# Reordered heads and projections, fewer whole steps, and a tail on unnormalised rows in a graph layer kernel

## The chip, the cores and the metric

One core of a Trainium2 chip runs the kernel. The metric is the device time of one execution in microseconds; lower is better. The kernel before takes 191.84 us (median of 3 runs, 191.70 to 192.15).

## What is computed

One layer on 128 nodes of 768 features: a two-stage graph attention (8 heads, then one), a linear attention with 12 heads, and a small feed-forward network. All in float32:

```python
xn = _layernorm(x, axis=-1)
# graph attention: gat_layer(xn, W1, 8 heads of 768, concat) -> elu -> gat_layer(h, W2, 1 head)
#   h = (x @ W).reshape(n, H, C); alpha_s, alpha_d = sum(h * a_s), sum(h * a_d)
#   e = leaky_relu(alpha_s[src] + alpha_d[dst]); e = exp(e - max per dst)
#   out = segment_sum(h[src] * e / (sum per dst + 1e-16)) + b          (4096 edges)
# mix: qkv = x @ qkv_w.T + qkv_b; q_p, k_p = relu(q, k @ proj_mat.T / 16) + 1e-3
#   out = q_p (k_p^T v) / (q_p . sum k_p);  out @ proj_w.T + proj_b
x = x + gnn(xn) + mix(xn)
x = x + gelu(_layernorm(x) @ in_weight.T + in_bias) @ out_weight     # 48 hidden
```

## The kernel before

All 128 nodes sit in the 128 partitions (or, turned, in the columns). The work is a list of 120 steps (STEPS, L37): each multiplies a 128 x 128 block of a turned left side with 128 rows of a 768-column weight matrix, into a bank pair of PSUM (acc, alternating by group). Groups of six steps are the eight heads of the first attention, queries, keys and values, and the output projection; one group of 48 steps is the second attention's weight. The order of groups is GROUPS (L35): heads 0 to 2, q, k, v, heads 3 to 7, layer 2, out.

A step is split unless its number is in WHOLE (L52). A split step needs the weight block cut in two fp32r parts: ScalarE casts the high part (split_hi, L310), VectorE subtracts for the low part (split_lo, L476), and TensorE runs three passes of two products (step, L659). A whole step is one pass of full f32 products straight on the loaded block. ScalarE casts six steps ahead (LEAD_HI), VectorE subtracts five ahead (LEAD_LO); seven blocks of parts exist (PARTS).

Weights come in loads of three steps (40 loads) into a ring of four (RAW). SyncE issues a load when the three steps four loads back have been subtracted (or, whole, multiplied). The vectors of a head's scores come on the same queue behind the previous head's scores.

Every engine runs the same loop over steps and hangs the other work on step numbers: stages_at (L70) gives for a head the stages from take to hidden_lo at its last step plus HEAD_AT, BESIDE_AT or TAIL_AT; pairs_at (L89) the work on a pair of mix heads at PAIR_STARTS plus PAIR_AT. So the order on an engine is fixed by these tables. The dense matrix of edge counts comes from one-hot rows of sources and destinations (hot), 32 + 32 blocks of 128 x 128 bf16: POOL makes 16 of them (L298, L302), VectorE 48 (hot_rows, L456), and count_edges (L688) multiplies them at step 10.

At the start, x lands in two halves, VectorE takes its statistics, POOL the reciprocal root (L300), VectorE normalises, TensorE turns (turn_halves, L616) and ScalarE copies (L325). Bias rows of q, k, v and out are added by a product of a selector (pick) with row_parts at the opening of a group (L656). At the end, behind the last product of attention (L782), VectorE adds x (L597), takes statistics, POOL the root (L305), VectorE normalises (L453), TensorE turns, ScalarE copies (L430), TensorE multiplies with w_in (L793), ScalarE applies GELU (L433), TensorE multiplies with w_out (L798), VectorE adds (L605) and SyncE stores. keep_warm (L624) issues products whose result nobody reads: 13 at the start and 11 at the end.

Of the kernel before, what the change touches and what calls it, by code (L numbers as in the profile page):

```python
# [12 lines left out]
P = 128  # L13
# [20 lines left out]
QKV_AFTER = 3  # L34
# [17 lines left out]
WHOLE = (0, 1, 2, 3, 4, 7, 8, 9, 10, 12, 13, 15, 18, 22, 24, 28, 30, 36, 48, 58, 64, 65)  # L52
# [4 lines left out]
WARM_START, WARM_END = 13, 11  # L57
# [7 lines left out]
HEAD_AT = dict(zip(STAGES, (1, 2, 6, 6, 6, 7, 7, 8, 10, 9, 11, 12, 13, 14, 16, 19)))  # L65
# [28 lines left out]
def build_gps_layer(nc, x, src, dst, w1, w2, qkv, proj, vectors, b1, rows, pm, w_in, b_in, w_out, out):  # L94
    ctx = ExitStack()
    with ctx:  # L96
# [27 lines left out]
        qk = sb("qk", [P, D])  # L124
        count = sb("count", [P, P])
# [16 lines left out]
        w_out_sb = sb("w_out_sb", [HID, D])  # L142
        f_hid = sb("f_hid", [HID, P])
        ends = sb("ends", [P, 2, EC], I32)
        endf = sb("endf", [P, 2, EC])
# [7 lines left out]
        minus_half, eps, top, ntop, den, dene, rden = (columns[:, k:k + 1] for k in range(7))  # L153
# [3 lines left out]

        masked = weight = score
# [3 lines left out]
        hot = scratch[:, 0:2 * EC * P // 2].bitcast(BF16).rearrange("p (a c n) -> p a c n", a=2, c=EC)  # L162
# [38 lines left out]
        diag_ready, row_psum, score_ready = sem("diag_ready"), sem("row_psum"), sem("score_ready")  # L201
# [3 lines left out]
        agg_psum, y_ready, neg_ready, elu_exp_ready = sem("agg_psum"), sem("y_ready"), sem("neg_ready"), sem("elu_exp_ready")  # L205
# [636 lines left out]
```

## Time and profile before

| | profiled execution |
| --- | --- |
| its own time | 191.82 us |
| span of the core in the trace | 190.1 us |
| TensorE (PE) busy | 180.6 us, 95% |
| weight loads (PEld) | 160.6 us, 84% |
| VectorE (DVE) | 159.2 us, 84% |
| ScalarE (ACT) | 135.2 us, 71% |
| GpSimd (POOL) | 14.6 us, 8% |
| HBM read | 55.17 MB, 292 GB/s over the span |

In 40 slices of 4.75 us each, a digit being tenths of the slice:

```profile
PE   4899999999999999999999999999999999999963
DVE  1499979969877999999999999999999679988422
ACT  3061536799999964989999998896985497862420
DMA  6999999999889999999898878996889986900002
```

The busy share of TensorE is 9 in nearly all slices; the first two and the last two are lower. A share of busy time is an average: which engine sets the time of a stretch is read from the order of work in it.

### The profile page before, as it was taken

How to read it: one execution, taken by the hardware profiler on the slowest of the kernel's cores; microseconds unless marked ns; L12 is line 12 of the kernel's file. 1: busy time of each engine (PE TensorE's matmuls, PEld its weight loads, DVE VectorE, ACT ScalarE, POOL GpSimd, SP SyncE). 2: the span in 40 equal slices, each digit the busy share in tenths (PEclk: the TensorE clock that was granted, in tenths of full speed). 3: DMA queues.
4: the chain of work that ended last, by engine and by line, in shares of the span. 5: the costliest groups of instructions: out<-in, count | busy, mean ns of one | idle time of the engine just before them, and what ended most of it. 6: DMA issues, size and time to landing. Idle time of an engine off the chain costs nothing.

```text
span 190.1 us, 3035 instructions
## 1 busy us (share of the span) xinstructions
PE 180.6 (95%) x1057; PEld 160.6 (84%) x1057; DVE 159.2 (84%) x326; ACT 135.2 (71%) x241; POOL 14.6 (8%) x29
## 2 busy tenths in 40 slices
PE   4899999999999999999999999999999999999963
PEld 5757587878889889899897898889998999999741
DVE  1499979969877999999999999999999679988422
ACT  3061536799999964989999998896985497862420
POOL 3699000000000000000000000000000000000010
PEclk9999999999999999999999999999999999999997
DMA  6999999999889999999898878996889986900002
GB/s 192 369 421 357 386 406 400 340 391 335 254 257 311 301 406 414 351 353 367 320 346 328 296 278 268 393 292 219 333 292 409 332 300 234 394 3 0 0 0 83
DMA packets 18802, 55.75 MB, mean 293 GB/s; under 512 B 1450, under 2 KB 2218, under 8 KB 18788
## 3 DMA queue, kind: packets, MB, share of 16 engines
q1 hardware_dynamic: 18356, 55.34, 80.2%
q10 hardware_dynamic: 432, 0.23, 0.4%
q8 instruction: 8, 0.13, 0.3%
q14 instruction: 6, 0.05, 0.1%
HBM read 55.17 MB, written 0.39 MB: 292 GB/s over the span
## 4 chain that ended last, share of the span: by engine, by line
issue 85%; POOL 7%; DMA 3%; PE 2%; DVE 1%; ACT 0%; ACTq 0%; POOLq 0%
POOL scratch L302 6%; DMA ends<-in_dst_dram 3%; PE acc L798 1%; PE small L793 1%; POOLq L96 0%; POOL scratch L298 0%; DVE yt L605 0%; POOL rstd L300 0%; PE wk L621 0%; DVE hf L453 0%; ACT et L430 0%; ACTq L318 0%; ACTq L317 0%; ACT f_hid L433 0%; POOL endf L295 0%
## 5 line engine op out<-in xcount | busy, mean ns | idle before, releaser
L479 DVE TENSOR_TENSOR w_lo<-raw,w_hi 128x768 fp32r<-128x768 f32 x98 | 88.9, 952 | 4.9 <-ACT w_hi L315 4.8
L315 ACT CAST w_hi<-raw 128x768 fp32r<-128x768 f32 x98 | 78.7, 842 | 15.2 <-DMA raw<-in_w_dram 11.1
L684 PE MATMUL acc<-raw,xT 128*128 128x384 f32 x88 | 30.8, 487 | 0.2 <-ACT xT L325 0.2
L684 PE MATMUL acc<-w_hi,xT_hi 128*128 128x384 f32 x88 | 26.0, 376 | 0.0
L684 PE MATMUL acc<-w_hi,hid_hi 128*128 128x384 f32 x96 | 25.7, 349 | 0.0
L684 PE MATMUL acc<-w_hi,hid_lo 128*128 128x384 f32 x96 | 24.4, 335 | 0.0
L684 PE MATMUL acc<-w_lo,hid_hi 128*128 128x384 f32 x96 | 24.4, 335 | 0.0
L684 PEld LDWEIGHTS acc<-raw,xT 128*128 128x128 f32 x88 | 16.1, 191 | 8.4 <-ACT xT L325 0.4
L684 PE MATMUL acc<-w_hi,xT_lo 128*128 128x384 f32 x88 | 22.5, 335 | 0.0
L684 PE MATMUL acc<-w_lo,xT_hi 128*128 128x384 f32 x88 | 22.4, 336 | 0.0
L513 DVE CUSTOM_DVE_ANT_0 qk<-h,vecs 128x768 f32<-128x768 f32 x18 | 17.1, 952 | 0.8 <-ACT h L336 0.8
L684 PEld LDWEIGHTS acc<-w_hi,hid_hi 128*128 128x128 f32 x96 | 16.4, 189 | 1.3 <-issue 1.0
L684 PEld LDWEIGHTS acc<-w_hi,hid_lo 128*128 128x128 f32 x96 | 17.4, 188 | 0.0
L684 PEld LDWEIGHTS acc<-w_lo,hid_hi 128*128 128x128 f32 x96 | 17.3, 188 | 0.0
L684 PEld LDWEIGHTS acc<-w_hi,xT_hi 128*128 128x128 f32 x88 | 15.1, 190 | 2.6 <-issue 0.7
L684 PEld LDWEIGHTS acc<-w_hi,xT_lo 128*128 128x128 f32 x88 | 15.9, 188 | 0.0
L684 PEld LDWEIGHTS acc<-w_lo,xT_hi 128*128 128x128 f32 x88 | 15.9, 188 | 0.0
L365 ACT ACTIVATE yt<-wk,b_sb 128x128 f32<-128x128 f32 x48 | 13.3, 377 | 0.7 <-PE wk L719 0.7
L305 POOL TENSOR_TENSOR rstd<-vpe,columns 128x1 f32<-128x1 f32 x1 | 0.6, 574 | 161.8 <-DVE vpe L449 161.8
L719 PEld LDWEIGHTS wk<-attT,h 128*128 128x128 f32 x96 | 11.9, 191 | 0.5
L719 PE MATMUL wk<-attT,h 128*128 128x128 f32 x96 | 12.0, 275 | 0.0
L302 POOL TENSOR_SCALAR scratch<-column,endf 128x128 bf16<-128x128 bf16 x15 | 11.1, 758 | 0.0
(103 smaller groups left out, 216.0 us busy)
## 6 DMA issues: line engine op xcount, KB each, us to landing
raw<-in_w_dram SPq DMA_DIRECT2D x31, 1152.0 KB, 7.2
vecs<-in_vectors_dram SPq DMA_DIRECT2D x9, 768.0 KB, 5.8
raw<-in_qkv_dram SPq DMA_DIRECT2D x6, 1152.0 KB, 7.6
raw<-in_proj_dram SPq DMA_DIRECT2D x2, 1152.0 KB, 6.0
raw<-in_w_dram SPq DMA_DIRECT2D x3, 384.0 KB, 4.6
out_dram<-yt SPq DMA_DIRECT2D x2, 192.0 KB, 1.9
x_sb<-in_x_dram ACTq DMA_DIRECT2D x1, 192.0 KB, 3.2
x_sb<-in_x_dram SPq DMA_DIRECT2D x1, 192.0 KB, 3.0
```

Of the source, the lines that this page charges most:

```text
L302: last = nc.gpsimd.tensor_scalar(hot[:, 0, c, :], column[:, :], endf[:, 0, c:c + 1], None, ALU.is_equal)
L305: nc.gpsimd.tensor_tensor(rstd[:, :], vpe[:, :], minus_half[:, :], ALU.pow).then_inc(rstd_ready, 1)
L315: nc.scalar.copy(w_hi[:, n % PARTS, :], raw_of(s)).then_inc(hi_done, 1)
L365: last = nc.scalar.activation(yt[:, t * P:(t + 1) * P], block(wk, t), ACT.Identity, bias=b1_sb[:, c, t:t + 1], scale=1.0)
L479: nc.vector.tensor_tensor(w_lo[:, n % PARTS, :], raw_of(s), w_hi[:, n % PARTS, :].bitcast(F32), ALU.subtract).then_inc(lo_done, 1)
L513: return nc.vector.tensor_tensor_reduce(out=qk[:, :], in0=h[:, c % 2, :], in1=vecs[:, a, :], scale=1.0, scalar=0.0, op0=ALU.mult, op1=ALU.add,
L684: last = nc.tensor.matmul(bank[:, a, 0:HALF], left, right[:, a * HALF:(a + 1) * HALF], start=opens and k == 0, stop=closes and k == len(pa ...
L719: last = nc.tensor.matmul(block(wk, t), h[:, c % 2, cols], attT[:, :], start=True, stop=True)
L793: last = nc.tensor.matmul(small[0:HID, 0:P], w_in_sb[:, t, :], et[:, t * P:(t + 1) * P], start=(t == 0), stop=(t == TB - 1))
L798: last = nc.tensor.matmul(acc[1 - G_OUT % 2][:, a, 0:HALF], f_hid[:, :], w_out_sb[:, a * HALF:(a + 1) * HALF], start=True, stop=True)
```

## The change

- Order of groups: head 0, q, k, v, heads 1 to 7, layer 2, out. The stages of head 0 come six steps later, the pairs of the mix start at steps 27 to 59 instead of 41 to 92.
- 12 whole steps instead of 22.
- The one-hot rows are made on VectorE by eight operations of 8 x 128 elements each (hot_run), with two edges interleaved; none on POOL. The count is made behind step 4.
- Start: x lands as two halves of rows; the normalised x is turned in three pieces of 1, 2 and 3 blocks; POOL builds the selectors pick before the first root.
- Bias rows of q, k, v are added at the end of the group. The first two loads come step by step.
- Scores: no diagonal matrix, the score column is broadcast as stationary operand; the minimum of the negated scores replaces maximum and negation; the 1e-16 is the start of the sum. ELU by min(exp(y + 1 - 1), 1) and max with y + 1, one activation less per head; the 1 is taken off in the two halves of hid.
- End: the rows before normalisation are turned, beside the statistics. The feed-forward weights are centred (each column less its mean, CENTRE_AT = 100), and 1/spread multiplies the product's 48 x 128 result (rstd spread by a product). No keep_warm at the end. The output is cut at 512 of 768 columns.

The core of the diff:

```diff
-QKV_AFTER = 3
+QKV_AFTER = 1
...
-WHOLE = (0, 1, 2, 3, 4, 7, 8, 9, 10, 12, 13, 15, 18, 22, 24, 28, 30, 36, 48, 58, 64, 65)
+WHOLE = (0, 1, 2, 3, 4, 27, 33, 38, 43, 48, 53, 58)
...
-WARM_START, WARM_END = 13, 11
+WARM_START, WARM_END = 13, 0
...
-HEAD_AT = dict(zip(STAGES, (1, 2, 6, 6, 6, 7, 7, 8, 10, 9, 11, 12, 13, 14, 16, 19)))
+HEAD_AT = dict(zip(STAGES, (1, 8, 12, 12, 12, 13, 13, 14, 16, 15, 17, 18, 19, 20, 22, 25)))
...
-PAIR_STARTS = (41, 53, 65, 71, 78, 92)
+PAIR_STARTS = (27, 33, 41, 47, 53, 59)
...
-SRC_BY_POOL, SRC_BEFORE_RSTD = 16, 1
-HOT_BEFORE_LO, HOT_BEFORE_SPLITS, HOT_REST_AT = 10, 19, 2
-COUNT_AT, COUNTED_AT = 10, 11
-SMALLS_AFTER, VECS_AFTER, FIRST_VECS_AFTER = 3, 4, 2
-ROW_SPLIT_AT = 8
+FFN_LOADS_AT, CENTRE_AT = 28, 100
+OUT_PARTS = ((0, 512), (512, D))
+HOT_RUN, HOT_PAIR, SINGLE_LOADS = 8, 2, 2
+HOT_BEFORE_LO, HOT_BEHIND_LO = 3, 5
+PIECES = ((0, 1), (1, 3), (3, TB))
+COUNT_AT, COUNTED_AT = 4, 9
+SMALLS_AFTER, VECS_AFTER, FIRST_VECS_AFTER = 2, 4, 4
+ROW_SPLIT_AT, LOW_ROWS_AT = 4, 5
...
-            sp.dma_start(x_sb[:, 0:HALF], x[:, 0:HALF]).then_inc(x_landed, 16)
+            sp.dma_start(x_sb[0:P // 2, :], x[0:P // 2, :]).then_inc(x_landed, 16)
+            sp.dma_start(ends[:, 0, :], src).then_inc(edges_landed, 16)
...
+                if u == FFN_LOADS_AT:
+                    sp.wait_ge(ffn_clear, 2)
+                    for tile, where in ffn_arrays:
+                        sp.dma_start(tile, where).then_inc(ffn_landed, 16)
...
+            nc.gpsimd.memset(row_sb[:, :], 0.0).then_inc(rows_clear, 1)
+            nc.gpsimd.iota(column[:, :, :], [[1, P], [0, HOT_PAIR]], base=0, channel_multiplier=0,
+                           allow_small_or_imprecise_dtypes=True).then_inc(column_ready, 1)
+            pool.wait_ge(ident_ready, 1)
+            for r in range(4):
+                nc.gpsimd.tensor_scalar(pick[:, r, :], ones[:, :], ident[:, r:r + 1], ident[:, LOW + r:LOW + r + 1],
+                                        ALU.mult, ALU.add).then_inc(pick_ready, 1)
+            pool.wait_ge(pick_ready, 4)
+            nc.gpsimd.tensor_scalar(pick[:, 3, :], pick[:, 3, :].bitcast(F32), ident[:, ROWS - 1:ROWS],
+                                    ident[:, LOW + ROWS - 1:LOW + ROWS], ALU.add, ALU.add).then_inc(pick_ready, 1)
+            for n in range(2):
+                pool.wait_ge(var_ready, n + 1)
+                nc.gpsimd.tensor_tensor(rstd[:, :], vpe[:, :], minus_half[:, :], ALU.pow).then_inc(rstd_ready, 1)
+                if n == 0:
+                    nc.gpsimd.memset(w_out_sb[:, :], 0.0).then_inc(ffn_clear, 1)
+                    nc.gpsimd.memset(f_hid[:, :], 0.0).then_inc(ffn_clear, 1)
...
+            for k, (t0, t1) in enumerate(PIECES):
+                act.wait_ge(xT_psum, k + 1)
+                piece = small[:, 0:P] if k == 0 else wk[:, k - 1, 0:(t1 - t0) * P]
+                nc.scalar.copy(xT[:, t0:t1, :].rearrange("p t n -> p (t n)"), piece).then_inc(xT_f_ready, 1)
+            act.wait_ge(xT_f_ready, len(PIECES))
+            nc.scalar.copy(xT_hi[:, :, :], xT[:, :, :]).then_inc(xT_hi_ready, 1)
...
-                nc.scalar.activation(et[:, :], yt[:, :], ACT.Relu, scale=-1.0).then_inc(neg_ready, 1)
-                act.wait_ge(neg_ready, c + 1)
-                nc.scalar.activation(et[:, :], et[:, :], ACT.Exp, scale=-1.0).then_inc(elu_exp_ready, 1)
+                nc.scalar.activation(et[:, :], yt[:, :], ACT.Exp, bias=minus_one[:, 0:1], scale=1.0).then_inc(elu_exp_ready, 1)
...
+            nc.scalar.copy(f_sum, small[0:HID, 0:P]).then_inc(f_sum_ready, 1)
+            act.wait_ge(f_pre_ready, 1)
+            act.wait_ge(ffn_clear, 2)
+            nc.scalar.activation(f_hid[0:HID, :], f_pre, ACT.Gelu, bias=b_in_sb[:, 0:1], scale=1.0).then_inc(gelu_ready, 1)
...
+            def hot_run(n):
+                a, r = n // (EC // HOT_RUN), n % (EC // HOT_RUN)
+                pairs = HOT_RUN // HOT_PAIR
+                like = [P, pairs, P, HOT_PAIR]
+                ends_of_run = endf[:, a, r * HOT_RUN:(r + 1) * HOT_RUN].rearrange("p (u c) -> p u c", c=HOT_PAIR)
+                nc.vector.tensor_tensor(hot[:, a, r * pairs:(r + 1) * pairs, :, :], column[:, :, :].unsqueeze(1).broadcast_to(like),
+                                        ends_of_run.unsqueeze(2).broadcast_to(like), ALU.is_equal).then_inc(hot_ready, 1)
...
+            for n in range(HOT_BEFORE_LO):
+                hot_run(n)
             dve.wait_ge(xT_hi_ready, 1)
-            nc.vector.tensor_tensor(halves(xT_lo[:, :, :].rearrange("p t n -> p (t n)")), blocks(wk),
-                                    halves(xT_hi[:, :, :].rearrange("p t n -> p (t n)").bitcast(F32)),
-                                    ALU.subtract).then_inc(xT_lo_ready, 1)
+            nc.vector.tensor_tensor(xT_lo[:, :, :], xT[:, :, :], xT_hi[:, :, :].bitcast(F32), ALU.subtract).then_inc(xT_lo_ready, 1)
...
-                link(dot(0))
-                nc.vector.tensor_scalar(diag[:, :], ident[:, :], alpha[:, 0:1], None, ALU.mult).then_inc(diag_ready, 1)
+                dot(0).then_inc(source_ready, 1)
+                dve.wait_ge(source_ready, c + 1)
...
-                link(nc.vector.tensor_tensor_reduce(out=masked[:, :], in0=leaky[:, :], in1=absent[:, :], scale=1.0,
-                                                    scalar=-3e38, op0=ALU.add, op1=ALU.max, accum_out=top[:, :]))
-                nc.vector.tensor_scalar(ntop[:, :], top[:, :], -1.0, None, ALU.mult).then_inc(top_ready, 1)
+                nc.vector.tensor_tensor_reduce(out=masked[:, :], in0=leaky[:, :], in1=absent[:, :], scale=-1.0,
+                                               scalar=3e38, op0=ALU.add, op1=ALU.min,
+                                               accum_out=ntop[:, :]).then_inc(top_ready, 1)
...
+                if i == CENTRE_AT:
+                    dve.wait_ge(sums_psum, 1)
+                    nc.vector.scalar_tensor_tensor(out=w_in_sb[:, :, :], in0=small[:, 0:HID].unsqueeze(1).broadcast_to([P, TB, HID]),
+                                                   scalar=-1.0 / D, in1=w_in_sb[:, :, :], op0=ALU.mult,
+                                                   op1=ALU.add).then_inc(centred, 1)
...
-                link(nc.vector.tensor_tensor(x_sb[:, cols], acc[G_OUT % 2][:, a, 0:HALF], x_sb[:, cols], ALU.add))
-            for a in range(2):
-                last = nc.vector.bn_stats(stats[:, a, :], x_sb[:, a * HALF:(a + 1) * HALF])
+                nc.vector.tensor_tensor(hf[:, cols], acc[G_OUT % 2][:, a, 0:HALF], x_sb[:, cols], ALU.add).then_inc(res_ready, 1)
+                dve.wait_ge(res_ready, a + 1)
+                last = nc.vector.bn_stats(stats[:, a, :], hf[:, cols])
             link(last)
-            norm(x_sb, hf, 2, yn_ready)
-            for a in range(2):
-                cols = slice(a * HALF, (a + 1) * HALF)
+            spread()
+            dve.wait_ge(f_sum_ready, 1)
+            dve.wait_ge(rstd_row_psum, 1)
+            nc.vector.tensor_tensor(f_pre, f_sum, plane[0:HID, 0:P], ALU.mult).then_inc(f_pre_ready, 1)
...
+                pe.wait_ge(hot_ready, 2 * EC // HOT_RUN)
                 for c in range(EC):
-                    last = nc.tensor.matmul(small[:, 0:P], hot[:, 1, c, :], hot[:, 0, c, :],
+                    u, k = c // HOT_PAIR, c % HOT_PAIR
+                    last = nc.tensor.matmul(small[:, 0:P], hot[:, 1, u, :, k], hot[:, 0, u, :, k],
...
-                nc.tensor.matmul(plane[:, 0:P], ones[:, :], diag[:, :], start=True, stop=True).then_inc(row_psum, 1)
+                nc.tensor.matmul(plane[:, 0:P], alpha[:, 0:1].broadcast_to([P, P]), ident[:, :],
+                                 start=True, stop=True).then_inc(row_psum, 1)
...
+                if i == CENTRE_AT:
+                    pe.wait_ge(ffn_landed, 16 * 3)
+                    for t in range(TB):
+                        last = nc.tensor.matmul(small[:, 0:HID], ones[:, :], w_in_sb[:, t, :], start=(t == 0), stop=(t == TB - 1))
+                    last.then_inc(sums_psum, 1)
...
-            pe.wait_ge(ffn_landed, 16 * 3)
-            take_wk(ynT_ready, 2)
-            turn_halves(hf, yn_ready, ynT_psum)
+            take_wk(x2T_ready, 2)
+            turn_halves(hf, res_ready, x2T_psum)
+            pe.wait_ge(centred, 1)
             for t in range(TB):
                 if t % 3 == 0:
-                    pe.wait_ge(ynT_ready, 1 + t // 3)
+                    pe.wait_ge(x2T_ready, 1 + t // 3)
                 last = nc.tensor.matmul(small[0:HID, 0:P], w_in_sb[:, t, :], et[:, t * P:(t + 1) * P],
                                         start=(t == 0), stop=(t == TB - 1))
             last.then_inc(ffn1_psum, 1)
+            pe.wait_ge(rstd_ready, 2)
+            nc.tensor.matmul(plane[0:HID, 0:P], rstd[:, 0:1].broadcast_to([P, HID]), ident[:, :],
+                             start=True, stop=True).then_inc(rstd_row_psum, 1)
             pe.wait_ge(gelu_ready, 1)
-            for a in range(2):
-                last = nc.tensor.matmul(acc[1 - G_OUT % 2][:, a, 0:HALF], f_hid[:, :],
-                                        w_out_sb[:, a * HALF:(a + 1) * HALF], start=True, stop=True)
-                last.then_inc(ffn2_psum, 1)
+            for a, (c0, c1) in enumerate(OUT_PARTS):
+                nc.tensor.matmul(acc[1 - G_OUT % 2][:, a, 0:c1 - c0], f_hid[:, :], w_out_sb[:, c0:c1],
+                                 start=True, stop=True).then_inc(ffn2_psum, 1)
 
 
```

## Rows read from the trace of the kernel before

**Rows 1.** Windows: stretch, its length, busy us of PE, PEld, DVE, ACT, POOL, clock, DMA, GB/s.

```profile
9.78:25.34 15.56, 15.56 (x81) 10.70 (x81) 14.16 (x54) 5.73 (x8) 9.37 (x13) 1.00 1.03 388
80.66:89.90 9.24, 9.24 (x61) 8.57 (x60) 9.07 (x21) 8.18 (x18) 0.00 (x0) 1.00 0.97 359
181.00:182.00 1.00, 0.18 (x2) 0.00 (x0) 0.43 (x2) 0.00 (x0) 0.53 (x1) 1.00 0.00 0
188.00:190.10 2.10, 0.00 (x0) 0.00 (x0) 0.00 (x0) 0.00 (x0) 0.00 (x0) 0.50 0.36 128
```

**Rows 2.** Timeline of TensorE, early steps: start, us, engine, line, operation, operands, records.

```profile
18.42 5.32 PE L684 MATMUL acc<-raw,xT 128*128 128x384 f32 x16
23.58 1.95 PE L692 MATMUL small<-scratch 128*128 128x128 bf16 x32
...
38.27 0.51 PE L684 MATMUL acc<-w_hi,xT_hi 128*128 128x384 f32 x2
...
39.31 0.51 PE L684 MATMUL acc<-w_hi,xT_hi 128*128 128x384 f32 x2
```

**Rows 3.** Timeline of VectorE, single operations and one head.

```profile
26.30 0.29 DVE L494 TENSOR_SCALAR pm_sb<-pm_sb 128x256 f32<-128x256 f32 x1
...
65.01 4.42 DVE L479 TENSOR_TENSOR w_lo<-raw,w_hi 128x768 fp32r<-128x768 f32 x5
...
80.85 0.95 DVE L513 CUSTOM_DVE_ANT_0 qk<-h,vecs 128x768 f32<-128x768 f32 x1
...
87.72 1.23 DVE L560 TENSOR_SCALAR scratch<-wk 128x1024 f32<-128x1024 f32 x1
...
90.59 0.95 DVE L513 CUSTOM_DVE_ANT_0 qk<-h,vecs 128x768 f32<-128x768 f32 x1
```

**Rows 4.** Timeline of TensorE, the products of a pair.

```profile
90.00 1.05 PE L743 MATMUL small<-scratch 128*128 128x128 f32 x8
...
134.59 0.55 PE L752 MATMUL small<-scratch,pair_att 128*128 128x65 f32 x4
134.95 0.60 PE L684 MATMUL acc<-w_hi,hid_hi 128*128 128x384 f32 x2
```

**Rows 5.** Timeline of all engines, the start.

```profile
2.40 5.36 PE L627 MATMUL small<-ones,ident 128*128 128x128 f32 x26 [2.40 <-POOL ident L292]
...
5.15 0.15 DVE L449 TENSOR_SCALAR vpe<-mv 128x1 f32<-128x1 f32 x1
...
6.88 0.62 POOL L298 TENSOR_SCALAR scratch<-column,endf 128x128 bf16<-128x128 bf16 x1
7.47 0.57 POOL L300 TENSOR_TENSOR rstd<-vpe,columns 128x1 f32<-128x1 f32 x1
8.03 11.12 POOL L302 TENSOR_SCALAR scratch<-column,endf 128x128 bf16<-128x128 bf16 x15
...
9.78 6.72 PE L684 MATMUL acc<-raw,xT 128*128 128x384 f32 x20 [0.18 <-ACT xT L325]
```

**Rows 6.** Timeline of all engines, the end.

```profile
172.07 0.44 PE L707 MATMUL plane<-diag,ones 128*128 128x128 f32 x2
...
178.12 0.56 DVE L597 TENSOR_TENSOR x_sb<-acc,x_sb 128x384 f32<-128x384 f32 x1 [2.52 <-PE acc L782]
...
180.96 0.57 POOL L305 TENSOR_TENSOR rstd<-vpe,columns 128x1 f32<-128x1 f32 x1 [161.81 <-DVE vpe L449]
...
182.19 0.85 PE L621 MATMUL wk<-ident,hf 128*128 128x128 f32 x6 [1.01 <-DVE hf L453]
...
183.28 1.51 PE L793 MATMUL small<-et,w_in_sb 128*48 128x128 f32 x12 [0.24 <-ACT et L430]
184.83 0.36 ACT L433 ACTIVATE f_hid<-small,b_in_sb 48x128 f32<-48x128 f32 x1 [1.22 <-PE small L793]
...
185.24 1.55 PE L798 MATMUL acc<-w_out_sb,f_hid 48*128 48x384 f32 x4 [0.45 <-ACT f_hid L433]
...
186.78 1.01 SPq L278 DMA_DIRECT2D out_dram<-yt  x2
```

More of the change, by code:

```diff
@@ L124, in build_gps_layer @@
         qk = sb("qk", [P, D])
+        dump = sb("dump", [P, D])
         count = sb("count", [P, P])
@@ L152, in build_gps_layer @@
         columns = sb("columns", [P, 8])
-        minus_half, eps, top, ntop, den, dene, rden = (columns[:, k:k + 1] for k in range(7))
+        minus_half, eps, ntop, den, rden, minus_one = (columns[:, k:k + 1] for k in range(6))
         mrec = sb("mrec", [P, 2])
+        f_sum, f_pre = score[0:HID, :], expo[0:HID, :]
         masked = weight = score
         leaky = expo
-        hot = scratch[:, 0:2 * EC * P // 2].bitcast(BF16).rearrange("p (a c n) -> p a c n", a=2, c=EC)
+        hot = scratch[:, 0:2 * EC * P // 2].bitcast(BF16).rearrange("p (a u n c) -> p a u n c", a=2, n=P, c=HOT_PAIR)
         qkT = scratch[:, 0:2 * D].rearrange("p (t a n) -> p t a n", t=TB, a=2)
@@ L272, in _ @@
                                      ).then_inc(vecs_landed, 16)
[L273 to L276 removed]
+            for a, (c0, c1) in enumerate(OUT_PARTS):
+                cols = slice(c0, c1)
                 sp.wait_ge(fin_ready, a + 1)
@@ L444, in link, with spread, norm @@
                 dve.wait_ge(dve_chain, chain[0])
-            def norm(tile, to, n, ready):
+            def spread():
                 link(nc.vector.bn_aggr(mv[:, :], stats[:, :, :]))
                 nc.vector.tensor_scalar(vpe[:, :], mv[:, 1:2], LN_EPS, None, ALU.add).then_inc(var_ready, 1)
+            def norm(tile, to, n, ready, pieces):
+                spread()
                 dve.wait_ge(rstd_ready, n)
-                for a in range(2):
-                    cols = slice(a * HALF, (a + 1) * HALF)
+                for t0, t1 in pieces:
+                    cols = slice(t0 * P, t1 * P)
@@ L453, in norm @@
                     nc.vector.tensor_scalar(to[:, cols], tile[:, cols], mv[:, 0:1], rstd[:, 0:1],
                                             ALU.subtract, ALU.mult).then_inc(ready, 1)
-            def hot_rows(first, end):
-                for n in range(first, end):
-                    a, c = (1, n) if n < EC else (0, SRC_BY_POOL + n - EC)
-                    last = nc.vector.tensor_scalar(hot[:, a, c, :], column[:, :], endf[:, a, c:c + 1], None, ALU.is_equal)
-                last.then_inc(hot_dst_ready, 1)
@@ L480, in split_lo @@
                                         ALU.subtract).then_inc(lo_done, 1)
-            hot_rows(HOT_BEFORE_LO, HOT_BEFORE_SPLITS)
+            for n in range(HOT_BEFORE_LO, HOT_BEFORE_LO + HOT_BEHIND_LO):
+                hot_run(n)
             for s in range(LEAD_LO):
@@ L626, in keep_warm @@
                 for _ in range(n):
-                    nc.tensor.matmul(small[:, 0:P], ident[:, :], ones[:, :], start=True, stop=True)
+                    nc.tensor.matmul(plane[:, 0:P], ident[:, :], ones[:, :], start=True, stop=True)
             pe.wait_ge(const_ready, 4)
@@ L631, in _ @@
             keep_warm(WARM_START)
-            turn_halves(xn, xn_ready, xT_psum)
+            for k, (t0, t1) in enumerate(PIECES):
+                pe.wait_ge(xn_ready, k + 1)
+                for t in range(t0, t1):
+                    to = small[:, 0:P] if k == 0 else wk[:, k - 1, (t - t0) * P:(t - t0 + 1) * P]
+                    last = nc.tensor.transpose(to, xn[:, t * P:(t + 1) * P], ident[:, :])
+                last.then_inc(xT_psum, 1)
             def stationary(s):
```

167 lines of the change are left out of this document (70 added, 97 removed).

## The prediction

> **What bounds the kernel now.** I read the busy shares and slices of the page first, then a table of stretches, then each engine's order of time. From the first weight step at 9.78 [rows 5] until shortly before the last sum is added at 178.12 [rows 6] TensorE's timeline has only small holes; its busy time equals the length of both long stretches [rows 1]. So the middle is bound by what TensorE has to stream, and a microsecond taken from it there is a microsecond of the result, as long as the others keep up. The others are close. In the first stretch the DMA share is 1.03 at 388 GB/s: the weights arrive no faster than that. In a head with a pair VectorE is busy 9.07 of 9.24 us. The two ends are another matter: at the start everything waits for one reciprocal root on GpSimd, at the end for a chain through five engines. The profiled execution took 191.82 us, its span 190.1; the median shown is 191.84, so both references are the same.
>
> **Steps (all on TensorE's path).** A step is either whole (one f32 product) or split (three products of halves). Four whole steps ran from 18.42 to 23.58, 1.29 us each; a split step takes 39.31 - 38.27 = 1.04 [rows 2]. Whole steps go from 22 to 12: 10 x 0.25 = **-2.5 us**. Each of the ten now needs a cast on ScalarE and a subtraction on VectorE, 0.87 us in a row of five (4.42 us, its last one overlapping) [rows 3].
>
> What may be late next in its place? I compare VectorE with TensorE for a head that has a pair, of which there are now six in seven heads. VectorE ran back to back from 80.85 to 90.59, 9.74 us, with five splits, two dots, maximum, normalise, a pair's features and one ELU [rows 3]. Add the lower half of the hidden layer, 0.87, and a pair's division, 0.4 (at most the 0.87 above), take off the diagonal and two [128 x 1] operations (no row here; by their size some 0.5): **10.5 us**. TensorE took 9.24 for the same head with six split steps, an aggregation and the features [rows 1]; one step becomes whole (+0.25), its pair's products are added (1.05 at most) and the pair's last product 0.36 [rows 4]: **10.9 us**, 10.7 if the products overlap. They are balanced, TensorE a little ahead as the bound. VectorE enters the heads with up to five steps in hand, since queries, keys and values ask nothing of it but splits and, at 0.87 against 1.04, it gains in them. ScalarE loses the Relu of each ELU, about what ten casts add. DMA: a step is 393 KB, at 388 GB/s 1.01 us, under the 1.04; the first 24 steps now carry one load of vectors instead of two. I put **+0.2 us** (bounds 0 and +2) for small waits beyond those of before.
>
> **Centring** of the first feed-forward weights adds six f32 products of 48 columns on TensorE at step 100, in the queue ahead of step 101. Two products of 65 columns take 134.95 - 134.59 = 0.36 [rows 4], so six take **+1.1 us** (0.8 to 1.6). VectorE's one operation there is covered by its five steps in hand; without that cover it costs some 0.4. The bias rows are the same eight products, moved to the end of the groups: nothing. The three feed-forward loads move on SyncE's queue from behind the last weights to load 28, in front of twelve weight loads; some 0.3 MB, 0.8 us at 388 GB/s, which the twelve steps loaded ahead hide.
>
> **Start.** Before, GpSimd waits for the edges, converts them, writes one one-hot row (0.62) and only then does the root, which ends at 8.04 although the variance was there at 5.3 (5.15 + 0.15); from it to the first step at 9.78 it is 1.74 [rows 5]. After, GpSimd has in front of the root a memset, an iota and five 128 x 128 operations for the selectors. The nearest row is 0.62, the pitch of fifteen such rows on GpSimd 0.74; I take 0.7, so five end near 6.4 and the root near 7.0 (6.7 to 7.9). From there three pieces of x normalised instead of two halves, with TensorE turning all of them before step 0, cost about the same 1.74, less 0.15. **-1.15 us** (-0.3 to -1.6).
>
> The 48 one-hot rows of VectorE and 16 of GpSimd become eight operations of 1024 bf16 elements on VectorE, all of them due before the edges are counted, now right behind step 4. That is the unknown: no row shows a bf16 operation with two tensors. Its bounds are the 1024-element f32 operation, 1.23 us (1.14 of pitch), and a quarter of that per element, 0.42. One row shows VectorE at about twice the pace: 256 f32 elements in 0.29, or 0.9 elements a ns, where the rows of 768 and 1024 move 0.8 with all their fixed part in [rows 3]; less a fixed 0.15 it is 1.8. I take that half price, 0.69. VectorE is then done with three at 10.2, with the low half of x at 11.1 and with all eight at 14.5; TensorE reaches the count at 8.6 + 5 x 1.29 = 15.05. Covered, 0. The stall begins at 0.76 us apiece and grows by eight times the excess. The Trainium skill, "VectorE: DVE Perf Modes", section on the perf-mode tier table, has tensor_tensor on 16-bit SBUF operands at double rate; no row here shows it, and by it the sum would stand as it is.
>
> The count reads its one-hot columns at a step of two elements. No row shows that; between 0 and a doubling of the count's 1.95 us [rows 2] I take 0, since what the array multiplies is the same.
>
> **End.** Before: the sum is added at 178.12, statistics follow, root from 180.96, normalise, turn 182.19, copy 182.75, first product 183.28, GELU 184.83, second product 185.24, output issued 186.78 [rows 6]. After, the rows are turned unnormalised, beside the statistics, and the root is applied behind the first product. The statistics are the same operations in another order, so the root starts at 180.96 and ends at 181.55 as now. The second half of the row is ready at 179.86 (three operations of 0.56 from 178.12), turned and copied by 180.95 (1.09, as from 182.19 to 183.28); the first product of that half takes two thirds of 184.83 - 183.28 and ends at 181.95, ScalarE's copy 0.3 later at 182.25. TensorE meanwhile spreads the root (a row product, 0.44 [rows 6]) until 182.4; VectorE multiplies (0.3), GELU takes 0.4 (185.24 - 184.83): the second product starts near 183.15 instead of 185.24, -2.1. Cutting the output at 512 of 768 columns makes the first product longer: the second issue comes 0.2 later and is smaller, +0.15. **-1.95 us** (-2.5 to +0.5). The 11 products that filled TensorE's wait are gone; they were off the path.
>
> **Sum:** -2.5 + 0.2 + 1.1 - 1.15 - 1.95 = -4.3; 191.82 - 4.3 = **187.5 us**.
>
> **Rivals.**
> B, the one-hot operations at full price: eight of 1.14 end at 18.2 instead of 15.05, a stall of 3.2: 190.7. For it: the second operand repeats each pair 128 times. Against: the double pace of the row above.
> C, the clock at the end. Granted clock was 1.00 while TensorE had work and 0.50, the lower level, in the last 2.1 us, after its last product [rows 1]. The 13 filling products at the start took 5.36 us, 0.41 each [rows 5]. Now transposes, product and second product lie between holes of 0.5 to 0.8 us with nothing to fill them. At 1.2 in place of 2.4 GHz the first product (1.5), the spread (0.44) and most of the second (1.5) lengthen by up to their own size less fixed parts, +2.5: 190.0. The Trainium skill, "TensorE: Matmul & The Clock Gate", section on HAM oscillation, warns that bursts between holes throttle the array; the trace shows 1.00 in a microsecond in which TensorE was busy for 0.18 [rows 1], which speaks against, though with the filler just before.
> D, slower: VectorE becomes the bound of the seven heads. Its place is steps 24 to 65; the price is seven times what it needs beyond TensorE's 10.8, less the five steps (5.2 us) in hand. It decides from 12.2 us a head: 7 x 1.4 - 5.2 = 4.6, and at the busy times of single operations (0.95 rather than 0.87) with a wait for the exponent in each head it would be 12.4: 193.5. Against it: operations queue at 0.87 in all chains of before.
> E, the start doesn't do what it says: selectors at 1 us apiece on GpSimd put the root at 8.5: 189.1.
>
> **Numbers.** Forecast 0.58 (186.2 to 189), B 0.12, C 0.10, E 0.07, two of these together near 191.8 0.04, D 0.09. Under 185.9 I see nothing but several lower bounds at once; the range 185.9 to 190.8 leaves out D, the pairs of mishaps and some 0.05 of the rest. A measurement here tells 0.2% from no change. Faster 0.87, same 0.04, slower 0.09.
>
> **What would show it.** First step near 8.6; one-hot operations of 0.6 to 0.7 us and a count with no hole before it; TensorE gapless from there, the twelve whole steps alone; no idle of TensorE ended by VectorE in steps 24 to 65; GELU ending 2.1 us nearer to the sum; granted clock 1.00 until the last product. A hole before the count proves B, 0.5 in the last slices C, holes in the heads D. The sum is wrong if DMA, at 388 GB/s with 3% to spare, can't hold the long split-only stretch of layer 2.

## The result, and the profile after

The changed kernel takes 194.88 us (median, 193.83 to 196.12) against 191.82 (191.70 to 192.15): ratio 1.0149, interval 1.0113 to 1.0185. It is slower by 1.5%; the forecast was 187.5 with a range up to 190.8. The profiled execution took 194.52 us with a span of 192.8, against 190.1 before: 2.7 us more. Two of the four executions had a mean granted clock of TensorE of 0.991 (195.25 and 196.12 us), the two others 1.00 (194.52 and 193.83 us), so the median holds some of the cost of a lower clock, and the profiled execution none.

Below are the page of the kernel after, cut to its totals and slices, and the windows that answer to [rows 1].

```profile
PE 178.2 (92%) x1069; PEld 162.1 (84%) x1069; DVE 159.8 (83%) x267; ACT 138.1 (72%) x245; POOL 7.4 (4%) x20
PE   6799976999999999999999989797999999999973
PEclk9999999999999999999999999999999999999999
DMA  5999999999995699897699949369999999930002
```

```profile
8.95:17.21 8.26, 8.26 (x55) 5.52 (x53) 7.33 (x12) 4.01 (x7) 0.00 (x0) 1.00 1.03 352
17.21:30.58 13.37, 10.28 (x61) 9.64 (x58) 10.61 (x17) 8.87 (x13) 0.00 (x0) 1.00 1.03 403
77.16:88.00 10.84, 10.84 (x73) 9.64 (x71) 9.66 (x20) 9.03 (x19) 0.00 (x0) 1.00 0.88 317
121.00:131.20 10.20, 7.48 (x46) 6.55 (x45) 10.10 (x20) 7.39 (x17) 0.00 (x0) 1.00 0.52 190
142.00:160.00 18.00, 17.94 (x104) 17.75 (x103) 17.54 (x21) 13.95 (x19) 0.00 (x0) 1.00 1.01 374
```

TensorE has less to do than before (178.2 us busy, 180.6 before) in a longer span. So time came not from work but from holes, and the slices say where: near 25 to 33 us and near 110 to 135. In the second window TensorE is busy for 10.28 of 13.37 us while DMA has a share of 1.03 at 403 GB/s: the weights come no faster. In the fourth it is busy for 7.48 of 10.20 us, DMA is at 0.52 and VectorE at 10.10: there VectorE is the bound. A head with a pair (third window) and layer 2 (fifth) have no holes to speak of.

The timeline of TensorE names the holes. These are the six large ones, with the idle time and what ended it in brackets:

```profile
23.13 0.61 PE L714 MATMUL acc<-w_hi,xT_hi 128*128 128x384 f32 x2 [0.45 <-DVE w_lo L498]
30.58 0.87 PE L631 MATMUL wk<-ident,qk 128*128 128x128 f32 x6 [2.64 <-ACT qk L416]
...
115.96 0.88 PE L631 MATMUL wk<-ident,scratch 128*128 128x128 f32 x6 [0.95 <-DVE scratch L576]
124.72 0.49 PE L739 MATMUL plane<-ident,alpha 128*128 128x128 f32 x2 [1.22 <-DVE alpha L525]
126.68 0.58 PE L714 MATMUL acc<-w_hi,hid_hi 128*128 128x384 f32 x2 [0.41 <-DVE w_lo L498]
131.15 0.33 PE L744 MATMUL plane<-ident,att 128*128 128x128 f32 x1 [1.08 <-ACT att L364]
```

A hole's cost is taken from start to start, less the normal spacing of the same pair of instructions; it is a little more than the idle time in brackets. So the six cost 0.62, 2.81, 1.08, 1.38, 0.58 and 1.25 us; with 0.23 at 142.28 that is 7.9. The kernel before had 0.49 at 40.84 and 0.47 at 120.16. So holes grew by 7.0 us: 3.4 in the early part, 4.5 in the late one, less the 1.0 of before. The ledger of the span: start -0.83, whole steps -2.5, centring +1.25, holes +7.0, end -2.5, together +2.4 of the 2.7 seen.

**The early hole.** TensorE stands for the copy of q on ScalarE. ScalarE's timeline shows what was in front of that copy (it starts a cast when the load has landed):

```profile
23.42 2.31 ACT L326 CAST w_hi<-raw 128x768 fp32r<-128x768 f32 x3 [0.41 <-DMA raw<-in_qkv_dram]
28.26 1.56 ACT L326 CAST w_hi<-raw 128x768 fp32r<-128x768 f32 x2 [2.54 <-DMA raw<-in_qkv_dram]
29.73 0.79 ACT L416 COPY qk<-acc 128x768 f32<-128x768 f32 x1
```

ScalarE takes its work in the order of the program and runs six steps ahead with its casts. Those of steps 15 and 16 stand ahead of the copy of q, and their load landed only at 28.26. The sums of q had been ready since step 12 began at 25.69. TensorE, waiting for the copy in order to turn it, didn't do step 14, whose parts were nearly there (in experiment 3 it starts at 27.80). Before, steps 7 to 15 were whole but for two, ScalarE waited as long for a load (2.07 and 2.98 us in its timeline between 20 and 27), but a whole step needs no cast and nothing of TensorE hung behind those waits.

**The late holes.** The change moves the turning of the mix output from step 98 to step 65, with it the cast ao_hi (to 66) and the subtraction ao_lo (to 65). VectorE there:

```profile
115.61 0.29 DVE L576 TENSOR_TENSOR scratch<-small,mrec 128x128 f32<-128x128 f32 x1
115.82 0.95 DVE L498 TENSOR_TENSOR w_lo<-raw,w_hi 128x768 fp32r<-128x768 f32 x1
...
117.01 0.16 DVE L549 RECIPROCAL columns<-columns 128x1 f32<-128x1 f32 x1
119.36 0.96 DVE L604 TENSOR_TENSOR ao_lo<-wk,ao_hi 128x768 fp32r<-128x768 f32 x1 [2.18 <-ACT ao_hi L432]
```

The turn needs the last pair's division (115.61), so TensorE stops for 0.95 us. VectorE then does one subtraction and three small operations and stands for 2.18 us, because ao_lo is next in its order and ao_hi comes from ScalarE at the step after, behind other work of ScalarE. Its lead over TensorE, 3 to 4 us through steps 59 to 69, is 1.0 us at step 70 and 0.15 at step 72; the next hand-overs through VectorE (124.72 and 126.68) then cost TensorE a hole each. The last of the six, at 131.15, looks alike but has another cause: it stays when the turn is moved away (experiment 1).

**The end**, the rows that answer to [rows 6]:

```profile
183.35 0.56 DVE L613 TENSOR_TENSOR hf<-acc,x_sb 128x384 f32<-128x384 f32 x1 [3.04 <-PE acc L820]
...
186.84 0.38 PE L836 MATMUL plane<-ident,rstd 128*48 128x128 f32 x2
187.04 0.26 ACT L443 COPY score<-small 48x128 f32<-48x128 f32 x1 [0.96 <-PE small L831]
187.33 0.28 DVE L620 TENSOR_TENSOR expo<-score,plane 48x128 f32<-48x128 f32 x1 [1.34 <-ACT score L443]
188.10 1.56 PE L840 MATMUL acc<-w_out_sb,f_hid 128*128 128x512 f32 x4 [0.88 <-ACT f_hid L446]
```

From the start of the sum to the second product it is 4.75 us, before 7.12; to the end of the span 9.45, before 11.98. The clock stays at 1.00.

### The profile page after: what moved, and what is told of

It reads as the page before. It is cut to its first block, busy times and chain, and to the rows that moved or that the text cites. A ratio compares the mean times of both kernels' runs of the same rounds, so it can differ in the third digit from the quotient of the medians.

```text
span 192.8 us, 3005 instructions
## 1 busy us (share of the span) xinstructions
PE 178.2 (92%) x1069; PEld 162.1 (84%) x1069; DVE 159.8 (83%) x267; ACT 138.1 (72%) x245; POOL 7.4 (4%) x20
## 4 chain that ended last, share of the span: by engine, by line
PE 74%; DMA 9%; DVE 7%; ACT 6%; issue 2%; POOL 0%; DVEq 0%; ACTq 0%; SPq 0%
PE acc L714 56%; DMA raw<-in_qkv_dram 7%; PE wk L752 4%; PE wk L762 3%; PE small L776 3%; ACT w_hi L326 3%; DMA x_sb<-in_x_dram 2%; DVE w_lo L498 2%; PE small L785 1%; DVE dump L525 1%; PE plane L739 1%; PE wk L631 1%; ACT yt L379 1%; PE small L831 1%; PE small L810 1%
## 5 line engine op out<-in xcount | busy, mean ns | idle before, releaser
L498 DVE TENSOR_TENSOR w_lo<-raw,w_hi 128x768 fp32r<-128x768 f32 x108 | 98.8, 953 | 10.2 <-ACT w_hi L326 9.7
L326 ACT CAST w_hi<-raw 128x768 fp32r<-128x768 f32 x108 | 86.3, 845 | 15.4 <-DMA raw<-in_qkv_dram 7.2
L714 PE MATMUL acc<-w_hi,xT_hi 128*128 128x384 f32 x108 | 30.6, 364 | 0.5 <-DVE w_lo L498 0.5
L714 PE MATMUL acc<-w_lo,xT_hi 128*128 128x384 f32 x108 | 27.6, 336 | 0.0
L714 PE MATMUL acc<-w_hi,xT_lo 128*128 128x384 f32 x108 | 27.6, 336 | 0.0
L525 DVE CUSTOM_DVE_ANT_0 dump<-h,vecs 128x768 f32<-128x768 f32 x18 | 17.2, 956 | 1.4 <-ACT h L348 1.0
L714 PE MATMUL acc<-raw,xT 128*128 128x384 f32 x48 | 17.0, 490 | 0.0
L714 PEld LDWEIGHTS acc<-raw,xT 128*128 128x128 f32 x48 | 8.7, 190 | 4.6 <-issue 0.3
L391 ACT ACTIVATE hid_hi<-hf,columns 128x768 fp32r<-128x768 f32 x8 | 7.5, 944 | 2.1 <-DVE hf L556 2.0
L348 ACT COPY h<-acc 128x768 f32<-128x768 f32 x9 | 7.3, 808 | 1.2 <-PE acc L714 1.2
```

Source lines behind the costliest of these rows:

```text
L326: nc.scalar.copy(w_hi[:, n % PARTS, :], raw_of(s)).then_inc(hi_done, 1)
L348: nc.scalar.copy(halves(h[:, c % 2, :]), blocks(acc[g % 2])).then_inc(h_ready, 1)
L391: nc.scalar.activation(hid_hi[:, c * TB:(c + 1) * TB, :].rearrange("p t n -> p (t n)"), hf[:, :], ACT.Identity, bias=minus_one[:, 0:1], sc ...
L498: nc.vector.tensor_tensor(w_lo[:, n % PARTS, :], raw_of(s), w_hi[:, n % PARTS, :].bitcast(F32), ALU.subtract).then_inc(lo_done, 1)
L525: return nc.vector.tensor_tensor_reduce(out=dump[:, :], in0=h[:, c % 2, :], in1=vecs[:, a, :], scale=1.0, scalar=0.0, op0=ALU.mult, op1=AL ...
L714: last = nc.tensor.matmul(bank[:, a, 0:HALF], left, right[:, a * HALF:(a + 1) * HALF], start=opens and k == 0, stop=closes and k == len(pa ...
```

## The experiments

Ratios are against the kernel before on the same chip; 0.01 is 1.9 us. Most intervals are 0.0035 either way, some 0.7 us, those of experiments 5 and 6 (four executions each) 0.007 to 0.0084. Gains by the medians set executions of different sessions against each other. The kernel after is at 1.0149.

**1. The turn of the mix output late again.**

```diff
-AO_TURN, AO_HI, AO_LO = (PAIR_STARTS[-1] + k for k in (6, 7, 6))
+AO_TURN, AO_HI, AO_LO = 90, 91, 90
```

> The changed kernel with one thing moved: the turn of the mix's attention output, its high half and its low half go from steps 65, 66 and 65 to 90, 91 and 90. Theory O (the place of this turn): in the changed kernel TensorE waits 0.95 us for it at step 65, VectorE then stands 2.18 us waiting for ScalarE's high half, and the holes of 1.22, 0.41 and 1.08 us at steps 70, 72 and 75 come from VectorE being that late. Moved away, all four go: 3.5 to 4.3 us less, about 190.7 us, and no idle of TensorE ended by VectorE or ScalarE between steps 60 and 80. Rival V (VectorE is simply overloaded there, with no whole step behind 58): only the first hole goes, 0.9 to 1.2 us less, about 193.6 us, and the holes at 70 to 75 stay.

191.62 us (191.00 to 193.35, ten executions), ratio 0.9990 (0.9951 to 1.0030): by the ratios one line gives back 3.1 us, all that the change had lost. The hole at the turn is gone, those at the row of head 7 and at the subtraction too; the one at head 7's turn_att (1.25) stays, against the expectation that all four would go. The three that went make 3.04 us, as much as the gain. So the moved turn is the larger cause by itself. The early hole is there (it costs 2.2 us, 2.07 of them idle), and in the profiled execution it had an aftermath. Windows of TensorE in that trace (busy, clock, DMA share, GB/s):

```profile
27.00:30.00 3.00, 0.93 (x6) 1.00 1.03 401
30.00:31.00 1.00, 1.00 (x7) 0.75 1.05 409
31.00:33.00 2.00, 2.00 (x8) 0.50 1.02 398
33.00:34.00 1.00, 1.00 (x5) 0.55 1.04 406
34.00:35.00 1.00, 1.00 (x8) 1.00 1.02 396
```

After the hole the granted clock was at the lower of its two levels, 1.2 GHz, for some 3 us. The same two products took 0.84 us instead of 0.51 and came every 0.64 us instead of every 0.35:

```profile
29.90 1.03 PE L631 MATMUL wk<-ident,qk 128*128 128x128 f32 x6 [2.07 <-ACT qk L416]
...
31.37 0.84 PE L714 MATMUL acc<-w_lo,xT_hi 128*128 128x384 f32 x2
32.01 0.84 PE L714 MATMUL acc<-w_hi,xT_lo 128*128 128x384 f32 x2
...
34.62 0.51 PE L714 MATMUL acc<-w_lo,xT_hi 128*128 128x384 f32 x2
34.97 0.51 PE L714 MATMUL acc<-w_hi,xT_lo 128*128 128x384 f32 x2
```

Three of the ten executions had a mean clock of 0.990 and took 192.95 to 193.35; the other seven, at 0.997 or more, 191.0 to 191.7. The two groups lie some 1.8 us apart. Only one execution of the slower group has a trace; that its neighbours lost their time at the same place is argued from the equal clock. The Trainium skill, "TensorE: Matmul & The Clock Gate", section on HAM oscillation, describes the array's clock falling again where waits for DMA of 3 to 5 us part its products; here it fell right behind an idle stretch of 2.07 us, and behind one of 2.64 us in the profiled execution of the kernel after it did not. This hole can't be the only occasion: the kernel before, which has no such hole, had a mean clock of 0.990 or less in 7 of its 25 executions beside this one (193.10 to 196.73 us), and no trace of one is kept.

**2. Early whole steps put back.**

```diff
-WHOLE = (0, 1, 2, 3, 4, 27, 33, 38, 43, 48, 53, 58)
+WHOLE = (0, 1, 2, 3, 4, 7, 8, 9, 10, 12, 13, 15, 27, 33, 38, 43, 48, 53, 58)
```

> The changed kernel with steps 7, 8, 9, 10, 12, 13 and 15 whole again: TensorE streams 7 x 0.25 = 1.75 us more before step 18. Theory M (the weights can't come sooner): until about step 18 the kernel goes at the pace of the loads, so the holes of 0.45 and 2.64 us at steps 10 and 13 shrink by what TensorE has more to do, and the time moves by -0.5 to +0.3 us, about 194.7. Rival T (TensorE bound at the start too, the holes come from the order on ScalarE and VectorE): 1.75 us are added to holes that change little, about 196.3. If the cast and the subtraction are what is late and not the data, the holes vanish wholly and 1 to 2 us are gained, about 193.2.

193.46 (192.81 to 194.23), ratio 1.0045 (1.0008 to 1.0082). Seven steps are dearer by 0.25 us each, 1.75 in all, and yet the kernel is faster by 1.4 us by the medians (2.0 by the ratios), as the third case of the expectation had it. The hole ahead of the turn is at most 0.6 us of idle, and ScalarE's copy comes 1.1 us sooner:

```profile
26.14 2.74 PE L714 MATMUL acc<-raw,xT 128*128 128x384 f32 x8
29.46 0.87 PE L631 MATMUL wk<-ident,qk 128*128 128x128 f32 x6 [0.57 <-ACT qk L416]
...
27.88 0.83 ACT L326 CAST w_hi<-raw 128x768 fp32r<-128x768 f32 x1 [4.01 <-DMA raw<-in_qkv_dram]
28.61 0.79 ACT L416 COPY qk<-acc 128x768 f32<-128x768 f32 x1
```

The load that ScalarE waits for lands 0.4 us sooner, and one cast less (that of step 15, now whole) stands between it and the copy. Step 18 starts at 35.09 instead of 35.95. The whole steps fill time in which TensorE would wait for the loads and for this copy; there their price is nothing. The late holes are as in the kernel after.

**3. Only the turn of q and k two steps later.**

```diff
-QK_TAKE, QK_TURN, QK_TURNED, V_TAKE = 0, 2, 1, 2
+QK_TAKE, QK_TURN, QK_TURNED, V_TAKE = 0, 4, 3, 2
```

> The changed kernel with the turn of queries and keys two steps later (four behind the last step of its group instead of two; ScalarE's copy of it three behind instead of one). Theory M (data): the copy of q that TensorE waits for stands on ScalarE behind the cast of step 16, which waits for its load until 28.3 us. With the turn behind step 15, TensorE can run step 14, whose parts are ready at 28.0, but then waits for step 15 (ready at 30.1): the hole of 2.64 us shrinks to about 1.3, and the gain is about 1 us, 193.7. Rival (the turn's place is all of it): 2.6 us gained, about 192.1. If the data is late for every step up to 18 whatever the order: no change, 194.7.

193.61 (193.02 to 194.35), ratio 1.0068 (1.0038 to 1.0099): 1.3 us less by the medians, 1.55 by the ratios. The one wait of 2.64 us became three for subtractions, 0.32, 0.79 and 0.36 us of idle at 27.80, 29.91 and 34.91. About half of the hole was thus the order (TensorE stood although step 14 could run); the other half comes out at other places, at steps whose casts wait for the same loads. Two of the ten executions had a mean clock of 0.988 and 0.991 and yet took 193.02 and 193.21 us, no more than the rest: a lower mean clock doesn't always cost time.

**4. Both causes undone** (the diffs of 1 and 2 together).

> The changed kernel with both repairs: the turn of the attention output at steps 90 and 91, and steps 7, 8, 9, 10, 12, 13, 15 whole again. If the two losses are separate, as theories O and T2 (early steps wait for cast and subtraction behind late loads, and whole steps need neither) have it, the gains of the two single runs add: 3.1 + 2.0 = 5.1 us less than the changed kernel, about 189.6 us, ratio 0.989. If they share a cause (VectorE's total work, of which the seven whole steps take 6 us away), they don't add, and this is within 1 us of the better one, 190.7 to 191.6. No hole of TensorE over 1 us before step 60, so the granted clock stays at 1.00 and the runs lie within 0.5 us of each other.

191.03 (190.45 to 191.92), ratio 0.9931 (0.9895 to 0.9966), better than the kernel before, but by the medians 0.8 us short of the sum of both gains (the four intervals together allow more than that). On top of experiment 1 the whole steps bring 0.6 us between the medians, and no execution of ten has a mean clock under 0.997. So it is in all 40 executions of the kernels with the seven early steps whole (experiments 2, 4, 5, 6, 8 and 9), while 7 of the 24 without them (the kernel after, experiments 1 and 3) are at 0.991 or less.

**5. The start: x by halves of its columns, the edges on ScalarE's queue** (on top of 4), so that the first weight load isn't behind the edges. The cut diff leaves out the waits for the two halves.

```diff
-            sp.dma_start(x_sb[0:P // 2, :], x[0:P // 2, :]).then_inc(x_landed, 16)
-            sp.dma_start(ends[:, 0, :], src).then_inc(edges_landed, 16)
+            sp.dma_start(x_sb[:, 0:HALF], x[:, 0:HALF]).then_inc(x_landed, 16)
...
-            act.dma_start(x_sb[P // 2:P, :], x[P // 2:P, :]).then_inc(x_landed, 16)
+            act.dma_start(x_sb[:, HALF:D], x[:, HALF:D]).then_inc(x_landed_2, 16)
+            act.dma_start(ends[:, 0, :], src).then_inc(edges_landed, 16)
```

> As f1_both, with x landing as in the kernel before: two halves of columns, statistics of the first half while the second lands, and both edge lists on ScalarE's queue, so that the weights are issued one DMA earlier. In the changed kernel the first statistics start at 4.98 instead of 3.85 us and the root at 6.52. Theory X (the row halves cost a microsecond): statistics at 3.9, but GpSimd is busy with the selectors until 6.25, so the root gains 0.3 and the first step comes at 8.7; weights 0.6 us earlier. About 0.3 us less than f1_both. Rival (the landing of x is what counts): 1.1 us less. If neither is on the path: no change.

190.38 (190.31 to 190.74), ratio 0.9865 (0.9795 to 0.9935). The statistics begin at 3.91 instead of 4.79, but the first step only at 8.64 instead of 8.76, since the root now waits for the selectors. The gain came from elsewhere: SyncE issues its first weight load at 1.24 instead of 2.04, and the load that ScalarE waits for lands at 26.27 instead of 27.20. These are the waits of ScalarE, first with the edges ahead of the weights (4), then without:

```profile
27.20 0.83 ACT L326 CAST w_hi<-raw 128x768 fp32r<-128x768 f32 x1 [4.03 <-DMA raw<-in_qkv_dram]
```

```profile
26.27 0.83 ACT L326 CAST w_hi<-raw 128x768 fp32r<-128x768 f32 x1 [4.24 <-DMA raw<-in_qkv_dram]
```

Step 18 moves by 0.63 us (34.41 to 33.78), 0.12 of them from the first step. So the first 30 us go by the stream of weights, and by when it begins. The edit moves x and the edges at once; how much each gives was not parted.

**6. Step 63 whole** (on top of 4), to give VectorE more lead ahead of head 7.

> As f1_both, with step 63 whole too. With the turn moved, holes of 1.25, 0.35, 0.25 and 0.18 us stay behind the last whole step (58), at steps 67 to 85, where VectorE needs 11.3 us a head (six splits) and TensorE 10.9. Rival V as far as it is left (VectorE overloaded there): 0.87 us off it closes these holes but for some 0.3, -1.5 + 0.25: 1.2 us less than f1_both. Against it: if the hole of 1.25 is the order of the stages alone (TensorE turns the weights of attention at step 75 behind ScalarE), nothing is gained and 0.25 is lost.

190.94 (190.59 to 191.57), ratio 0.9884 (0.9801 to 0.9968), the same as 4. The hole at head 7's turn_att stays at 1.22 us, so one subtraction fewer, some ten steps earlier, doesn't reach it. Four more whole steps, 66, 69, 72 and 75, were to be tried on the kernel after; that kernel gave no result, so it stays open whether more room for VectorE at the place itself would close the holes.

**7. The end and the centring alone, in the kernel before**, with its own order of heads, whole steps and start. The diff is that of the change for these parts.

> The kernel before with the change's end alone: rows turned unnormalised, weights centred at step 100, root applied behind the first product, no filling products at the end, output cut at 512, feed-forward loads at load 28. From the traces of the two kernels the end costs 9.45 instead of 11.98 us behind the sum, and the centring 1.25 us at step 100: about 1.3 us less than before, ratio 0.993. By my prediction's terms 0.85 less. If the filler or the later landing mattered (the clock falls in the end), the end takes 1 to 2.5 us more: 0 to +1.5.

191.95 (190.81 to 196.16), ratio 0.9943 (0.9891 to 0.9995). The span is 189.2 against 190.1, although the first step came 0.25 late in that execution; from the sum (179.38) to the end of the span it is 9.8, before 11.98. The centring's products take 1.26 us (from 156.04 to the next step at 157.30), in the kernel after 1.25. The end's gain and the centring's price hold by themselves, together some 1.1 us of gain (0.1 to 2.1). Its mean clock lay between 0.98 and 1.00, as in some executions of the kernel before, so the interval is wide.

**8. The kernel of experiment 5 with head 7's turn one step later, and 9. the kernel of experiment 5 unchanged beside it.**

```diff
+LATER_7 = ("turn_att", "turned_att", "aggregate", "add_b1")
...
-            if i == LAST[g] + k]
+            if i == LAST[g] + k + (c == 7 and name in LATER_7)]
```

The diff is against the kernel of experiment 5.

> The x-in-columns kernel with turn_att, turned_att, aggregate and add_b1 of head 7 one step later. In that kernel TensorE stood 1.08 us at 125.84 for head 7's att, which ScalarE wrote at 125.40. Theory S (the stages of head 7 are simply placed too early for a VectorE that no longer leads): one layer-2 step of 1.04 us goes ahead of the transpose, so the hole shrinks from 1.25 us to about 0.2 and the time from 190.4 to 189.4. Rival (VectorE is itself the bound there, as in the recorded case D): the wait moves to the next w_lo or to aggregate and the time stays within 0.3 us of 190.4.

> The x-in-columns kernel unchanged, beside the one above on the same chip. 190.4 us, the time it had before (190.31 to 190.74); the ratio to the kernel before 0.9925 against runs of before at 191.8.

190.38 (190.20 to 191.14), ratio 0.9914 (0.9881 to 0.9946), against 190.43 (190.17 to 190.85), ratio 0.9916 (0.9886 to 0.9946). The hole is gone and the time is the same. TensorE and VectorE in the kernel with the turn later:

```profile
128.24 1.60 PE L757 MATMUL wk<-attT,h 128*128 128x128 f32 x12 [0.22 <-ACT attT L374]
137.85 0.59 PE L719 MATMUL acc<-w_hi,hid_hi 128*128 128x384 f32 x2 [0.51 <-DVE w_lo L503]
...
133.27 0.96 DVE L503 TENSOR_TENSOR w_lo<-raw,w_hi 128x768 fp32r<-128x768 f32 x1 [0.79 <-ACT w_hi L329]
```

Of the 1.06 us by which the hole shrinks in the traces (1.27 to 0.21), steps 72 to 78 keep 0.52 (8.59 us against 9.11). The step behind at 137.85 gives it back: it starts 1.83 us behind the step before it, in the other kernel 1.28. VectorE has little to spare there (14.21 of 15 us busy from 130 to 145), and what it stands, 0.79 us, it stands for a cast that ScalarE does behind the moved add_b1; DMA is at a share of 1.03. Which of them sets the pace was not parted. What the traces show is that a hole removed ahead of tight engines reappears at a later hand-over. The kernel of experiment 5 is the best of the study, with that of 8 beside it: 1.4 us under the kernel before on the same chip.

## Why the prediction was wrong

- **The step that failed: "I put +0.2 us (bounds 0 and +2) for small waits beyond those of before."** It was +7.0. The argument compared paces (0.87 against 1.04 us for VectorE, 1.01 against 1.04 for DMA) over the heads, and the holes came at two places outside them: 3.4 us before step 18, 4.5 us from step 65 on. For the early place it had no balance of stock for the first 30 us, where the share of DMA was already 1.03 in [rows 1]. With every early step split, TensorE asks for weights sooner, each must be cast six steps ahead, and the in-order ScalarE holds the copy of q behind a cast that waits for its load. The prediction took early split steps as -0.25 us each; by experiment 2 seven of them bring nothing there: with them split the kernel takes 1.4 to 2.0 us more than with them whole. Its own row of a share of 1.03 should have said so.
- **A move that the prediction never costed,** which made the late holes. It read PAIR_STARTS as pairs of the mix moved earlier and priced their products. AO_TURN, AO_HI and AO_LO hang on the last of them and went from steps 98 and 99 to 65 and 66. What stands ahead of these three on each engine's queue was not looked at: 3.1 us by experiment 1.
- **Right: the price of steps.** A whole step took 1.29, a split one 1.04 as before. **Right: the balance of a head.** VectorE took 10.62 us with five splits (from 88.11 to 98.73 of its timeline; forecast 10.5), TensorE 10.8 (10.7 to 10.9), and VectorE's lead held steady. So the seven heads did not fall behind by pace, as rival D had it; the one idle of TensorE that VectorE ended in steps 24 to 65 is that of the moved turn. **Missed: what follows.** Behind step 58 no step is whole, and head 7's stages lie beside six splits for every six steps. The stall of 2.18 us made VectorE the bound there (3.1 us); the hole of 1.25 us at head 7's turn_att stays without the stall, and its cause is argued (too little lead), not shown: experiment 6 left it as it was, and experiment 8 shrank it without a gain in time.
- **Right: the one-hot operations.** Eight at 0.6 us, forecast 0.69, and the count without a hole before it, so rival B fell:

```profile
8.65 1.90 DVE L479 TENSOR_TENSOR scratch<-column,endf 128x1024 bf16<-128x1024 bf16 x3
11.40 3.09 DVE L479 TENSOR_TENSOR scratch<-column,endf 128x1024 bf16<-128x1024 bf16 x5
```

  Here the trace agrees with the tier table of the Trainium skill, "VectorE: DVE Perf Modes", which has tensor_tensor on 16-bit operands at double rate: 1024 elements every 0.6 us, against the 1.14 that the prediction had for 1024 f32 elements, though the second operand repeats each pair. The stride of the count cost nothing (1.81 us from start to next step, 1.76 before).
- **Mis-sized: the start,** -0.83 instead of -1.15. The selectors were done at 6.25, where the prediction had 6.4, but x landed at 4.98, and the variance came at 6.43, not 5.3:

```profile
2.11 1.51 POOL L301 IOTA column<- 128x256 bf16 x1
3.62 1.73 POOL L305 TENSOR_SCALAR pick<-ones,ident 128x128 fp32r<-128x128 f32 x4
4.98 0.56 DVE L483 BATCH_NORM_STATS2 stats<-x_sb 128x6 f32<-128x384 f32 x1 [4.98 <-DMA x_sb<-in_x_dram]
5.45 0.80 POOL L309 TENSOR_SCALAR pick<-pick,ident 128x128 fp32r<-128x128 f32 x1
6.52 0.57 POOL L313 TENSOR_TENSOR rstd<-vpe,columns 128x1 f32<-128x1 f32 x1 [0.27 <-DVE vpe L462]
```

  With the halves by rows both must land before the first statistics; with halves by columns (experiment 5) they begin 0.9 us sooner.
- **Mis-sized: centring,** +1.25 instead of +1.1, within its bounds. **Mis-sized: the end,** -2.5 instead of -1.95, at its lower bound.
- **Rival C** fell at the end, where the clock stayed at 1.00 through holes of 0.5 to 0.9 us. A fall of the clock behind a hole was seen at another place: behind the early one, of 2.07 us idle, in experiment 1.
- **The warning at the end** about layer 2 was not needed: 374 GB/s at a share of 1.01, and TensorE busy 17.94 of 18.00 us.
- Taken together: 194.5 less the 7.0 us of holes is 187.5, the forecast. That the rest meets it so closely is luck in part, errors that cancel: -0.55 at the end and the -0.2 of waits (counted in the 7.0) against +0.3 at the start, +0.15 for centring and 0.3 that the ledger doesn't place.

Open: whether the kernel of experiment 4 has less than the sum of its parts. The 0.8 us are within the intervals. The kernel after was not run beside experiment 2, and a gain of 0.9 us, as step 18 shifts in its trace, would close the gap; it wasn't run again. Open too: where the clock falls in the slower executions of the kernel before.

## What to carry to other kernels

Compare paces in the steady part, but at the start count stock: what has landed by when, against what is asked for, and leave the dear work on TensorE where the loads set the time anyway. For every table entry that moves, list all names computed from it and walk each through the queues of its engines: a copy behind a cast that waits for a load, or a subtraction due one step before the cast that feeds it, stops engines that have other work ready. A lead of a few microseconds is spent by one such stall, and then the next hand-overs show holes.

## What was unexpected of the hardware

- A single idle stretch of TensorE of 2.07 us was followed in the one trace of its kernel by some 3 us at 1.2 GHz; after one of 2.64 us, in another kernel, the clock stayed at 2.4 GHz. Executions of the first kernel fall in two groups, 191.0 to 191.7 us at a mean clock of 0.997 or more and 192.95 to 193.35 at 0.990.
- On GpSimd an iota of 256 bf16 elements took 1.51 us, while a tensor_scalar of 128 f32 elements with two column operands came every 0.43 us, less than the 0.74 of the one-hot rows in [rows 5].
